# Silu reads PSUM directly, TensorE does two adds, and one quad's input is shared by columns

## What was changed

- The front's sums (convolution and z projection) stay in PSUM banks G3, G1 (both high parts, side by side) and G2 until `silu`, which reads them in four Silu instructions; the copies to `raw` are gone.
- `x1 = ... + beta + x`: TensorE adds x and beta (an identity matmul with a row of beta) onto the scaled output in PSUM, and ScalarE copies the sum to SBUF; VectorE did it in one operation.
- The result's `y16` is added by an fp16 identity matmul in PSUM, and ScalarE copies the sum out; VectorE did it in one operation.
- The input of quad 3 was shared by blocks (VectorE 2 of 4). Now it is shared by columns: VectorE 240 of 512 of all four blocks, GpSimd 272; only 240 columns of B are copied to `PB`. All four scans of the quad wait for both.
- The order of the steps is new on every engine. GpSimd makes its part of quad 3 ahead of the first product.

```diff
+FRONT = (3, 1, 4, 2)
-OURS = {3: 2}
+SPLIT = {3: 240}
...
             def rest(k, s):
-                n = OURS[s]
+                cs = slice(SPLIT[s], T)
...
-                nc.gpsimd.tensor_tensor(D[:, s % NDBU, n:QUAD, :], us[:, n:QUAD, :],
-                                        Bs[:, h, w, :].unsqueeze(1).to_broadcast([128, QUAD - n, T]),
+                nc.gpsimd.tensor_tensor(D[:, s % NDBU, :, cs], us[:, 0:QUAD, cs],
+                                        Bs[:, h, w, cs].unsqueeze(1).to_broadcast([128, QUAD, T - SPLIT[s]]),
                                         ALU.mult).then_inc(dbu_p.sem, 1)
...
                     inputs(g, 2)
+                    rest(g, 3)
                     product(g, 0)
-                    rest(g, 3)
...
-            def evac(k, n, src, after):
...
-                    nc.scalar.activation(raw[:, 0, part(v)], src[:, 0:T - H * v], ACT.Identity,
-                                         bias=cb[:, v:v + 1]).then_inc(front_ev.sem, 1)
...
-                    nc.scalar.copy(raw[:, 1, part(v)], src[:, 0:T - H * v]).then_inc(front_ev.sem, 1)
...
-                nc.scalar.activation(u[:, place(k) % 2, :], raw[:, 0, :], ACT.Silu).then_inc(silued.sem, 1)
...
+            def silu(k, *src):
...
+                for v in range(2):
+                    act.wait_ge(front_mm.sem, front_mm.at(k, FRONT[v]))
+                    nc.scalar.activation(u[:, place(k) % 2, part(v)], src[v], ACT.Silu, bias=cb[:, v:v + 1])\
+                        .then_inc(silued.sem, 1)
...
-                nc.scalar.activation(z[:, k % ZS, :], raw[:, 1, :], ACT.Silu).then_inc(silued.sem, 1)
+                for v in range(2):
+                    act.wait_ge(front_mm.sem, front_mm.at(k, FRONT[2 + v]))
+                    nc.scalar.activation(z[:, k % ZS, part(v)], src[2 + v], ACT.Silu).then_inc(silued.sem, 1)
...
-                nc.scalar.copy(PB[:, :], Bs[:, h, w, :]).then_inc(b_put.sem, steps_to(k, s))
+                n = SPLIT.get(s, T)
+                nc.scalar.copy(PB[:, 0:n], Bs[:, h, w, 0:n]).then_inc(b_put.sem, steps_to(k, s))
...
+            def keep_x1(k, src):
+                act.wait_ge(x1_sum.sem, x1_sum.at(k))
+                nc.scalar.copy(x1, src[0:C, :]).then_inc(x1_done.sem, 1)
...
+            def result(m, src):
+                act.wait_ge(f_x2.sem, f_x2.at(m))
+                nc.scalar.copy(x1_of(m), src[0:C, :]).then_inc(f_out.sem, 1)
...
-                n = OURS.get(s, QUAD)
-                nc.vector.tensor_tensor(D[:, s % NDBU, 0:n, :], us[:, 0:n, :],
-                                        PB[:, :].unsqueeze(1).to_broadcast([128, n, T]), ALU.mult)\
+                n = SPLIT.get(s, T)
+                nc.vector.tensor_tensor(D[:, s % NDBU, :, 0:n], us[:, 0:QUAD, 0:n],
+                                        PB[:, 0:n].unsqueeze(1).to_broadcast([128, QUAD, n]), ALU.mult)\
...
-            def add_x(k, o):
-                dve.wait_ge(post_dve.sem, post_dve.at(k, 1))
-                dve.wait_ge(xq_in, count(k, 16, 16))
-                nc.vector.scalar_tensor_tensor(out=x1[:, :], in0=o[0:C, :], scalar=bet, in1=xq[:, :],
-                                               op0=ALU.add, op1=ALU.add).then_inc(post_dve.sem, 1)
...
+            def add_x(k, o):
+                pe.wait_ge(post_dve.sem, post_dve.at(k, 1))
+                pe.wait_ge(xq_in, count(k, 16, 16))
+                mm(o[0:C, :], idbet, xq[:, :], start=False, stop=True, skip_group_check=True).then_inc(x1_sum.sem, 1)
...
+            def x2_feed(m, o):
+                pe.wait_ge(f_yb.sem, f_yb.at(m))
+                mm(o[0:C, :], id16[:, :], y16[:, :], start=False, stop=True).then_inc(f_x2.sem, 1)
```

More of the change, by code:

```diff
@@ L925, in iteration @@
                     decay(g, 0, 1)
-                if there(g + 1) and g > 0:
-                    front_evac(g + 1, 3, G1)
                 if there(g - 2):
@@ L931, in iteration @@
                     decay(g, 0, 2)
+                if there(g + 1) and g > 0:
+                    silu(g + 1, G3[:, :], G1[:, 0:H], G2[:, :], G1[:, H:T])
+                if there(g):
                     decay(g, 0, 3)
-                if there(g + 1) and g > 0:
-                    silu(g + 1)
-                if there(g):
                     decay(g, 1, 0)
-                    decay(g, 1, 1)
-                if there(g + 1):
-                    state_rows(g + 1, G0)
+                if inside(g - 12):
+                    result(g - 12, G0)
+                if place(g + 3) == 0 and later(g + 3):
+                    group_square(g + 3, PB, 1)
                 if there(g - 2):
                     token_copy(g - 2, G2)
+                if there(g):
+                    decay(g, 1, 1)
                 if place(g + 3) == 0 and later(g + 3):
-                    group_square(g + 3, PB, 1)
+                    group_square(g + 3, PB, 2)
                 if there(g):
                     decay(g, 1, 2)
-                if place(g + 3) == 0 and later(g + 3):
-                    group_square(g + 3, PB, 2)
+                if there(g + 1):
+                    state_rows(g + 1, G3)
                 if there(g):
@@ L951, in iteration @@
                     output(g - 11, G1)
+                if place(g + 3) == 0 and later(g + 3):
+                    group_scale(g + 3, PB, 1)
                 if there(g):
@@ L954, in iteration @@
                 if there(g + 1):
-                    parts(g + 1, 0, G3)
-                    parts(g + 1, 1, G0)
+                    parts(g + 1, 0, G0)
+                    parts(g + 1, 1, G3)
                 if there(g):
                     decay(g, 2, 1)
+                    put_b(g, 3)
                 if there(g + 1):
                     softplus(g + 1)
-                if place(g + 3) == 0 and later(g + 3):
-                    group_scale(g + 3, PB, 1)
                 if there(g):
@@ L967, in iteration @@
                 if there(g):
-                    put_b(g, 3)
                     decay(g, 2, 3)
+                if there(g + 2):
+                    norm(g + 2)
                 if inside(g - 10):
                     square_x2(g - 10, G2)
-                if there(g + 2):
-                    norm(g + 2)
                 if there(g - 1):
                     inv_ln(g - 1, 0, G3)
+                if there(g):
+                    decay(g, 3, 0)
+                if there(g - 1):
                     inv_std(g - 1, 0)
+                if inside(g - 10):
+                    inv_ln_x2(g - 10, G0)
+                if ahead(g + 11):
+                    chunk_mean(g + 11)
+                if there(g):
+                    decay(g, 3, 1)
+                if inside(g - 10):
+                    inv_std_x2(g - 10)
+                if there(g):
+                    decay(g, 3, 2)
+                if there(g - 1):
+                    keep_x1(g - 1, G1)
+                if there(g):
+                    decay(g, 3, 3)
+                if ahead(g + 11):
+                    chunk_dev(g + 11)
+                if there(g):
+                    decay(g, 4, 0)
                 if place(g + 3) == 0 and later(g + 3):
@@ L981, in iteration @@
                 if there(g):
[L982 to L1003, removed]
+                    decay(g, 4, 1)
                 if there(g - 1):
                     square(g - 1, 1, G0)
[L1006 to L1009, removed]
+                if inside(g - 10):
+                    hidden(g - 10, 0, G2)
                 if there(g):
@@ L1035, in iteration @@
                     hidden_bias(g - 10, 2)
+                if place(g + 3) == 0 and later(g + 3):
+                    group_scale(g + 3, PB, 3)
                 if there(g):
@@ L1093, in beginning @@
                     act.wait_ge(front_mm.sem, front_mm.at(0, 3 + v))
-                    nc.scalar.copy(z[:, 0, part(v)], DA[v][:, 0:T - H * v]).then_inc(front_ev.sem, 1)
+                    nc.scalar.copy(z[:, 0, part(v)], DA[v][:, 0:T - H * v]).then_inc(z_kept, 1)
                 norm(1)
@@ L1303, in iteration @@
             def iteration(g):
+                if there(g):
+                    scan(g, 0, 0)
+                if there(g - 1):
+                    gate(g - 1, 0)
+                if there(g - 2):
+                    token_norm(g - 2, G0)
                 if place(g + 3) == 0 and later(g + 3):
                     aggregate(g + 3)
+                if there(g):
+                    scan(g, 0, 1)
+                    inputs(g, 1)
+                    scan(g, 0, 2)
                 if there(g - 1):
-                    gate(g - 1, 0)
-                if there(g):
-                    scan(g, 0, 0)
-                    scan(g, 0, 1)
-                if there(g - 2):
-                    token_norm(g - 2, G0)
-                if there(g):
-                    scan(g, 0, 2)
-                    inputs(g, 1)
+                    gate(g - 1, 1)
                 if place(g - 10) == 0 and early(g - 10):
@@ L1319, in iteration @@
                     scan(g, 0, 3)
```

(112 more changed lines are left out.)

160 lines of the change are left out of this document (67 added, 93 removed).

## The program it belongs to

```python
u = gn(x) as tokens                                   # (8, 4096, 96)
xm, z = split(u @ in_proj_w.T)                         # 192 each
xm = silu(causal_conv(xm, 4 taps) + conv_b)
dt, Bm, Cm = split(xm @ x_proj_w.T)                    # 6, 16, 16
delta = softplus(dt @ dt_proj_w.T + dt_proj_b)
h_t = exp(delta_t * A) * h_(t-1) + delta_t * B_t * u_t # 192 x 16 states, over t
y = (sum_n h_t * C_t + xm * D) * silu(z)
x = x + layernorm(y @ out_proj_w.T) * ln_gamma + ln_beta
t = x + attn_without_softmax(layernorm(x))             # 6 heads
out = t + q(relu(q(layernorm(t)) @ q(W1).T + b1)) @ q(W2).T + b2
```

## The kernel as it stood

| | |
|---|---|
| median of 3 runs | 2617.11 us |
| the profiled execution's own time | 2615.23 us |
| its span | 2613.3 us |
| VectorE (DVE) busy | 2538.6 us, 97% |
| GpSimd (POOL) busy | 2411.7 us, 92% |
| ScalarE (ACT) busy | 2379.0 us, 91% |
| TensorE (PE) busy | 2132.9 us, 82% |
| scans, 1,536 in all (L1210) | 1642.4 + 222.4 us |
| chain that ended last | DVE 48%, issue 23%, ACT 16%, POOL 8%, PE 4% |

### Its profile

One profiled execution on the slowest core, in us unless ns is written; L12 is line 12 of the kernel. 1 busy time (PEld: TensorE's weight loads), 2 busy tenths in 40 slices (PEclk: granted clock), 3 DMA queues, 4 the chain that ended last, 5 costly groups with the idle time before them and its releaser, 6 DMA issues.

```text
span 2613.3 us, 34371 instructions
## 1 busy us (share of the span) xinstructions
PE 2132.9 (82%) x9844; PEld 774.2 (30%) x9844; DVE 2538.6 (97%) x2503; ACT 2379.0 (91%) x3971; POOL 2411.7 (92%) x718
## 2 busy tenths in 40 slices
PE   6677777888888888888888888888888888888878
PEld 3222223323323323323323323323323323323323
DVE  6999999999999999999999999999999999999996
ACT  5777778999999999999999999999999999999977
POOL 4999999999999999999999999999999999999981
PEclk8888888899999999999999999999999999999979
DMA  6455555655656656555656565565566565556533
GB/s 249 165 188 165 175 178 168 201 190 189 212 190 192 207 191 203 195 196 194 199 200 197 192 202 196 192 203 195 191 207 199 184 202 192 186 197 200 171 124 88
DMA packets 171161, 494.43 MB, mean 189 GB/s; under 512 B 23040, under 2 KB 44672, under 8 KB 154144
## 3 DMA queue, kind: packets, MB, share of 16 engines
q1 hardware_dynamic: 170976, 492.25, 56.8%
HBM read 400.28 MB, written 91.88 MB: 188 GB/s over the span
## 4 chain that ended last, share of the span: by engine, by line
DVE 48%; issue 23%; ACT 16%; POOL 8%; PE 4%; DMA 1%; SPq 0%; DVEq 0%; ACTq 0%; POOLq 0%
DVE R L1210 32%; DVE D L1192 8%; ACT DA L837 5%; POOL R L663 3%; POOL D L642 3%; DVE yv L1231 2%; ACT dl L809 2%; DVE xq L1241 1%; ACT un L764 1%; ACT rs L848 1%; ACT PB L823 1%; DVE th L1249 1%; DVE xt L1301 1%; DVE q L1296 1%; ACT fsq L886 1%
## 5 line engine op out<-in xcount | busy, mean ns | idle before, releaser
L1210 DVE TENSOR_TENSOR_SCAN R<-DA,R,D 128x512 f32<-128x512 f32 x1344 | 1642.4, 1265 | 21.4 <-ACT DA L837 19.9
L663 POOL TENSOR_TENSOR R<-R,Cs 128x2048 f32<-128x2048 f32 x383 | 1456.0, 3817 | 103.8 <-DVE R L1210 103.3
L837 ACT ACTIVATE DA<-ds,kept_w 128x512 f32<-128x512 f32 x1536 | 1044.3, 686 | 158.3 <-DVE R L1210 145.5
L642 POOL TENSOR_TENSOR D<-us,Bs 128x2048 f32<-128x2048 f32 x193 | 736.7, 3817 | 8.5 <-DMA us<-lo_d 8.1
L1192 DVE TENSOR_TENSOR D<-us,PB 128x2048 f32<-128x2048 f32 x191 | 363.2, 1901 | 5.7 <-ACT PB L823 5.7
L1523 PE MATMUL Y<-R,kept_w 128*32 128x512 f32 x2048 | 289.6, 659 | 9.0 <-POOL R L663 8.9
L1480 PE MATMUL G<-un,wcv 96*128 96x512 f32 x512 | 261.5, 658 | 20.6 <-ACT rs L848 10.6
L1210 DVE TENSOR_TENSOR_SCAN R<-DA,D 128x512 f32<-128x512 f32 x192 | 222.4, 1204 | 8.7 <-ACT DA L837 8.7
L1446 PE MATMUL G<-sq,kept_w 96*96 96x512 f32 (+1 forms) x256 | 145.5, 651 | 78.0 <-ACT h L900 46.7
L1527 PE MATMUL Y<-R,kept_w 128*32 128x256 f32 x2048 | 158.3, 434 | 5.5 <-POOL R L663 5.5
L1446 PE MATMUL G<-st,kept_w 128*64 128x256 f32 (+1 forms) x384 | 112.5, 485 | 57.4 <-ACT st L800 57.4
(11 more groups left out here) (224 smaller groups left out, 3323.5 us busy)
## 6 DMA issues: line engine op xcount, KB each, us to landing
Bs<-bc_d SPq DMA_DIRECT2D x128, 512.0 KB, 5.2
us<-lo_d SPq DMA_DIRECT2D x64, 1024.0 KB, 6.6
ds<-lo_d SPq DMA_DIRECT2D x64, 1024.0 KB, 6.5
Cs<-bc_d SPq DMA_DIRECT2D x128, 512.0 KB, 4.8
us<-hi_d SPq DMA_DIRECT2D x64, 512.0 KB, 7.2
ds<-hi_d SPq DMA_DIRECT2D x64, 512.0 KB, 4.6
lo_d<-dl SPq DMA_DIRECT2D x64, 256.0 KB, 2.0
lo_d<-du SPq DMA_DIRECT2D x64, 256.0 KB, 2.0
```

What stands on the lines that cost most here:

```text
L642: nc.gpsimd.tensor_tensor(shaped(D[:, s % NDBU, :, :], s), low(us, s) if s in LOWS else high(us), of_states(Bs, s), ALU.mult).then_inc(don ...
L663: nc.gpsimd.tensor_tensor(shaped(R[:, s, :, 0:T], s), shaped(R[:, s, :, 1:S], s), of_states(Cs, s), ALU.mult).then_inc(hc_done.sem, 1)
L837: nc.scalar.activation(DA[j % NDA][:, :], ds[:, i, :], ACT.Exp, scale=A[:, j:j + 1]).then_inc(exp_done.sem, 1)
L1210: nc.vector.tensor_tensor_scan(R[:, s, q, 1:S], DA[j % NDA][:, :], D[:, s % NDBU, q, :], before, ALU.mult, ALU.add).then_inc(scanned.sem, 1)
```

## On the chip

Change in run time: -3.5%.

The changed kernel took 2523.06 us (median of 4 runs, 2518.64 to 2531.32) against 2616.86 us before. The ratio is 0.9649, 95% interval 0.9636 to 0.9661: 3.5% faster, 94 us, where 53 us were forecast and 2540 us was the lower end of the range.

What follows compares the result with a forecast made beforehand. VectorE was taken to bound the kernel. About 52 iterations at 0.9 us (47 us) and some 11 at 0.5 us (5 us), the tail little changed, made about 53 us off: 2563 us, between 2540 and 2605 us.

Steps and rivals of the forecast that it cites:

- about a third of the 1.3 us comes back as waits: Steady iteration: of 1.3 us taken off VectorE, about a third returns as waits, leaving 0.9 us gained, 38.3 us per iteration.
- the first eleven iterations: Some 11 iterations carrying only the add of x: 0.5 us gained in each, 5 us together.
- VectorE bounds the steady part: Steady part: VectorE is the bound, busy 995.5 of 1000 us, with an iteration of about 39.2 us.
- the nominal 0.72 and 0.66 us had to be cut for the overlap of neighbours: VectorE's two adds and 0.07 us of quad 3's input: counted as 1.3 us per iteration, not 1.45, as neighbouring operations overlap.
- ScalarE saves 0.5 to 0.7 us: ScalarE per iteration: Silu out of PSUM against two added copies nets 0.5 to 0.7 us less work, leaving 37.3 us.
- GpSimd stands at 37.7 us: GpSimd per iteration: 64 more columns of quad 3's input add 0.13 us, giving 37.7 us with almost no slack left.
- TensorE is off the path: TensorE gains one fp32 and one fp16 matmul, but is busy for 83% and does not set the pace.

## Afterwards

### Why the prediction was wrong

The direction and the bounding engine were right. The time was 2523 us, 40 us below the forecast of 2563 us and 17 us below the range. The step that failed is "about a third of the 1.3 us comes back as waits": nothing came back. That is 21 of the 40 us (0.4 us in each of 52 iterations), and alone it would have left the forecast at 2542 us, inside the range. Two more terms were missing or small: a wait of the kernel before that went too (0.2 us per iteration net, about 10 us), and the first eleven iterations (4 us). The start and the last iteration gave 3.5 us back. These terms are read from the two profiled executions, which lie 84 us apart; the last 10 us are the distance of these two executions from their medians.

**VectorE bounds the steady part: held.** It was busy for 995.5 of 1000 us before and 998.5 after. The main cause of the outcome is that VectorE lost work: the two adds (of x, and of the result) stood in its row with 0.643 and 0.582 us per iteration, the smaller share of the input of quad 3 with 0.067 us, together 1.29 us of the 1.49 us that the steady iteration lost (39.08 to 37.58 us). The forecast had 1.3 us for them. With both adds put back on VectorE, and idle-time matmuls on TensorE to hold its clock, the iteration was 38.92 us and the kernel took 2601 us, 78 us more than the changed kernel, of which the adds' own steps are 71 us. All the rest of the change was in place there, the new order too, and gave 0.16 us per iteration (39.08 to 38.92). With the result's add alone put back it took 2567 us, 44 us more.

That the nominal 0.72 and 0.66 us had to be cut for the overlap of neighbours was right. The Trainium skill (Perfetto Trace Analysis, Optimizing Scalar/DVE Operations) says that part of an instruction's profiled latency overlaps with the next instruction; this trace agrees, with 722 ns recorded and 643 ns from start to start.

**A third of it comes back as waits, so 0.9 us per iteration: this step failed.** Nothing came back. The forecast reasoned that three engines within 0.6 us of each other, tied by the two PSUM banks through which ScalarE hands the decays to VectorE's scans, lose to each other. ScalarE's work fell from 37.8 to 36.8 us, GpSimd's is 37.5 us, and the new iteration is 37.6 us with VectorE and GpSimd both busy for over 99.8% of it. The likely reason that the three rows fit into each other is that the small steps were placed anew; no run has the moved adds in the old order, so this is not shown. Near balance alone was no ground for a waiting charge here. Waits do come where the fit is lost: with only the result's add back on VectorE the iteration was 0.82 us longer, 0.58 us of it the add and 0.24 us longer steps around it.

**A wait that was there went, too: missed.** Before, five ScalarE steps stood between two decays, and the scan behind the scaling of the output started 0.24 us late on average; after, that step is as long as its operation. In the kernel before, with one decay put ahead of one of those steps, that wait went but half came back behind another operation, and the kernel gained 6 us of 2615. So ScalarE's order made the wait, and one swap does not take it away. With the new order the step stayed at 0.65 us even where the front's sums were copied through SBUF again.

**ScalarE saves 0.5 to 0.7 us: direction right, size a little short.** Its busy time fell by 0.9 us; Silu from PSUM cost 688, 597, 466 and 393 ns, as much as the copies it replaced, to within 25 ns. This room was a condition of the gain. With the front's sums copied through SBUF again, ScalarE's work was 38.4 us per iteration, more than the 37.6 us that the changed iteration lasts; VectorE waited for it, and the kernel took 2618 us (one run), all of the gain lost. The iteration was 39.28 us, so 0.9 us of it is not ScalarE's work but waits, perhaps of that placement of the copies.

**GpSimd stands at 37.7 us: held** (37.53), and so did the reading that it has almost no slack left. It is now the second bound, within 0.1 us of the iteration. With the input of quad 3 shared by blocks and GpSimd's steps in the old order the kernel took 2534 us, 11 us more, so this part is not the main cause.

**TensorE is off the path: true before and after, but not between.** In the changed kernel its steady clock was 1.00, and VectorE waited for it 0.2 us in 1000. With both adds back on VectorE it idled for 1.2 and 2.1 us on end, the clock fell to half behind that, and the kernel took 2680 us, 2.3% more than before the change (ratio 1.0235). The Trainium skill (TensorE: Matmul & The Clock Gate, Part 1) says that the default state is throttled and activity releases the throttle; the trace agrees: a clock of 0.89 in the steady part of that kernel, 0.99 with matmuls put into the two gaps. For the measured change itself the clock explains little: it rose from 0.97 to 1.00, but all that VectorE stopped losing to waits, for whatever reason, is about 0.2 of the 1.49 us.

**The first iterations were under-sized.** The forecast gave the 11 iterations without a feed-forward part 0.5 us each, 5 us; they gained 9.2 us together, of which the add of x is 6.4 us. It was uneven: the first eight gained 1.24 us each, the next three lost 0.75 us together. In the first image the scans' waits for decays fell from 15.8 to 4.8 us in 320 us, while the gating of `y` began to wait for TensorE (7.4 us). Which part of the change did that, no run tells.

### What to carry to other kernels

Where one engine is busy for 99.5% of a stretch, count the work taken off it whole, by start-to-start times, and give a wait a term only where the trace shows a place for it, one that may go as well as one that may come. That held for this offload; the way back did not mirror it (both adds put back cost 157 us, not the 70 us of their own steps). An offload needs room on the engine that takes it: here Silu read PSUM directly and paid for the two copies that the adds needed. And before work leaves TensorE, look at the gaps it fills: small matmuls put between two waits can hold the clock for all that comes behind.

### What the runs showed of the hardware

- TensorE's granted clock has a price far from the gap. Gaps of 1.2 and 2.1 us within 6 us were followed by matmuls at half clock (3.62 us for four fp32 matmuls of 512 columns, 1.98 us at full clock), and the loss came out as a wait on ScalarE and then on VectorE: the iteration was 40.70 us, and 38.92 us with the gaps filled. Matmuls with unread results, 6 per iteration, brought the kernel from 2680 to 2601 us.
- ScalarE's Silu from PSUM costs nearly what a copy from PSUM costs: 688 against 671 ns with bias and 597 against 582 ns without, at 128x512 fp32, and 466 against 463 ns and 393 against 368 ns at 128x256.
- VectorE operations of 96x512 to 128x512 last about 80 ns longer in the records than from their start to the start of the next: 722 against 643 ns for the add of x, 661 against 582 ns for the result's add, 1265 against 1184 ns for a scan.
- The four runs of the changed kernel spread by 13 us (2518.6 to 2531.3 us); those of the kernel before by 1 us beside them, and by 7 us over twelve others (2611.7 to 2619.0 us). In the changed kernel the mean granted clock goes with the time: 0.963 at 2531 us, 0.980 at 2519 us. In the profiled one the steady part had no stretch at half clock and the first 500 us had 147 us, so the spread is likely to sit in the first images. The trace of the kernel with quad 3 shared by blocks fits: 102 us at half clock in the first 500 us, and a first image of 294.6 us against 303.1 us. It was not tested by itself.
